# Expert tiles in eight buffers with a two-row bias product, and the two expert layers joined in the last three turns instead of ahead of them

## The chip, the cores and the metric

One core of one Trainium2 chip runs the whole program. The time is device microseconds of one execution. TensorE is called PE here, with PEld for its weight loads; VectorE is DVE, ScalarE is ACT, GpSimd is POOL, SyncE is SP. PE, DVE and ACT reach the PSUM banks; all of them, and the DMA engines, reach SBUF.

## The reference, cut to what matters

Tokens of 32 sequences (196 image patches, 77 text rows, width 256) go through two blocks: attention with a low-rank feed-forward layer, then retention with a layer of eight experts. The change touches the last step, where each token takes one expert:

```python
xt = x.reshape(-1, Dq)                                  # 32 * 273 rows of 256
logits = xt @ gate_w + gate_b
idx = jnp.argmax(logits, axis=-1)
all_out = jnp.einsum('td,edh->teh', xt, expert_w) + expert_b[None]   # 8 experts, 256 -> 512
onehot = jax.nn.one_hot(idx, expert_w.shape[0], dtype=x.dtype)
sel = jnp.einsum('te,teh->th', onehot, all_out)
out = sel @ out_w + out_b                               # 512 -> 256, added to the residual
```

There is nothing nonlinear between an expert's matrix and `out_w`, so both kernels multiply the two first (one 256 x 256 matrix and one bias row for each expert) and then send each token through one matrix.

## The kernel before, in words

The program has three stages, each a block in which the five engines run their own streams and meet at a barrier at the end.

**Stage 1** embeds the patches: 49 blocks of 128 patches, each 18 products of 128x256 on PE (L214), split into high and low halves by ACT and DVE, stored to `h_img`. ACT and POOL then split the weights into halves (`split_hi`, L282, and `split_lo`, L186) in two rounds, since `wo`, `v1`, `rwq` and `rwk` are loaded over the places of the first round (`second_loads`, L197, waited for by `second_in`). Beside that PE joins the expert layers: for each expert `ewT` (512 KB, a transposed expert matrix) is loaded by SP in two buffers, PE makes two products of four 128x256 f32 matmuls (L231), DVE writes the high and the low half (L271, L273) and ACT stores both to `moe_dram` (L322). The biases follow (L235, L277).

**Stage 2** is a software pipeline over turns i = -1 ... 34. In a turn five parts of different sequences run side by side: E (projection of i + 1), A (attention of i), F (rest of the first block, i - 1), R (retention, i - 2), O (output of retention, gate and placing of rows, i - 3). Turns 4 to 29 are one loop; the others are written out. The turns from 32 on have no A: turn 32 has F, R, O, turn 33 has R and O, turn 34 only O. What stands in which order in a turn is written out by hand for each engine in its own `turn` (SP L484, POOL L560, ACT L697, DVE L937, PE L1257). Four PSUM banks are shared by all products that are not scores or weighted values: `USES` (L422) lists the products in PE's order with the part and the bank of each. PE waits with `free` until the earlier use of a bank has been read, readers wait with `full` and count the bank free with `y_free`. Scores have banks 0 and 1 (`S_BANK`), which nothing else uses.

At the end of O each token's row (its sum of residual and retention, its normed value, its number) is written to the region of its expert in the DRAM tensor `rows`.

**Stage 3** takes those rows in 76 tiles of 128 rows of one expert each. SP first loads the joined matrices (two of 2 MB, L1446) and eight bias rows (L1448), writes a block of empty rows behind each expert's region (L1450 to L1454), and DVE works out the place and the expert of each tile (L1491 to L1537). Then for tile t:

- SP waits until buffer t mod 4 has been sent, reads the place into a register (L1460) and loads 258 KB (L1461)
- PE transposes the normed half (two of 128x128, L1567); ACT writes the high half (L1485), DVE the low one (L1541)
- PE makes six 128x256 products in the one-pass type fp32r (L1576: high by high, high by low, low by high, two halves each) and adds the bias as a product of a row of ones with the expert's bias row, in f32 (L1577)
- DVE adds the residual (L1546), and POOL scatters the 128 rows to `out` by their numbers (L1471)

PE transposes tile t + 1 before the products of tile t. `tile` has four buffers; `x_hi`, `x_lo` and the PSUM banks of both steps have two.

Of the kernel before, what the change touches and what calls it, by code (L numbers as in the profile page):

```python
# [38 lines left out]
def build(nc, xT, txt, consts, w, out):  # L39
    ctx = ExitStack()  # L40
    with ctx:
# [7 lines left out]
        moe_dram = nc.dram_tensor("moe_dram", (2, P, 2, NE, D), F32, kind="Internal").ap()  # L49
# [56 lines left out]
        with stage1:  # L106
# [22 lines left out]
            ewT = sb1("ewT", [P, 2, 4, D])  # L129
            moe = [sb1(f"fused_{n}", [P, 2, 2, D], F32R) for n in ("hi", "lo")]  # L130
            ebT = sb1("ebT", [P, 4, NE])
            ow = sb1("ow", [P, 4, D])
            ob = sb1("ob", [NE, D])
            tok_w_in, patch_in, const_in = sem("tok_w_in"), [sem(f"patch_in{k}") for k in range(EB)], sem("const_in")
            second_in, moe_out = sem("second_in"), [sem(f"moe_out{k}") for k in range(2)]
            w_hi, w_lo, patch_hi_done, patch_lo_done = (sem(n) for n in ("w_hi", "w_lo", "patch_hi_done", "patch_lo_done"))
            emb_ps, emb_saved, emb_out = sem("emb_ps"), sem("emb_saved"), [sem(f"emb_out{k}") for k in range(EB)]
            expert_in, ew_in = sem("expert_in"), [sem(f"ew_in{k}") for k in range(2)]
            fuse_ps, fuse_hi, fuse_saved = (sem(n) for n in ("fuse_ps", "fuse_hi", "fuse_saved"))
# [26 lines left out]
            def _(sp):  # L166
# [35 lines left out]
            def _(pe):  # L202
# [20 lines left out]
                pe.wait_ge(expert_in, 48)  # L223
                pe.wait_ge(emb_saved, TOK_BLOCKS)
                for n in range(2 * NE):
                    e, kd = n // 2, n % 2
                    pe.wait_ge(ew_in[e % 2], 16 * (e // 2) + 16)
                    if n >= 4:
                        pe.wait_ge(fuse_saved, n - 3)
                    for t in range(4):  # L230
                        mm = nc.tensor.matmul(psum[n % 4][:, 0:D], ewT[:, e % 2, t, kd * P:(kd + 1) * P], ow[:, t, :],  # L231
                                              start=(t == 0), stop=(t == 3))
                    mm.then_inc(fuse_ps, 1)
                for t in range(4):
                    mm = nc.tensor.matmul(psum[4][0:NE, 0:D], ebT[:, t, :], ow[:, t, :], start=(t == 0), stop=(t == 3))  # L235
                mm.then_inc(fuse_ps, 1)

            @block.vector
            def _(dve):
# [25 lines left out]
                for n in range(2 * NE):  # L265
                    dve.wait_ge(fuse_ps, n + 1)
                    e, kd = n // 2, n % 2
                    if e >= 2 and kd == 0:

                        dve.wait_ge(moe_out[e % 2], 32 * (e // 2))  # L270
# [61 lines left out]
        with stage2:  # L332
# [171 lines left out]
            def _(pool):  # L504
# [55 lines left out]
                def turn(i, L, E, A, F, R, O):  # L560
# [3 lines left out]
                    if F:  # L564
                        attention_lo(a, 8)
# [1098 lines left out]
```

## Time and profile before

| | us |
|---|---|
| runs | 2956.19, 2958.07, 2960.7 |
| median | 2958.07 |
| profiled execution, its own time | 2953.21 |
| its span | 2951.3 |
| stage 1 (to the first instruction of stage 2) | 189.4 |
| stage 2 | 189.4 to 2636.2 |
| stage 3 before the first transpose | 2636.2 to 2661.4 |
| stage 3, tile loop to the last residual sum | 2661.4 to 2941.3 |
| after it, to the end | 10.0 |

The profile is read by stage. The share of busy time over the whole span (PE 93%, DVE 61%, ACT 41%, POOL 37%) mixes the stages: the turns of stage 2 take four fifths of the span and hide what the last 300 us look like.

### The profile page before, as it was taken

To read this page: it belongs to the slowest core of one execution; us is meant where nothing else is said; L and a number is where in the kernel's file an instruction comes from. 1 tells how busy PE (TensorE), PEld (TensorE's weight loads), DVE (VectorE), ACT (ScalarE), POOL (GpSimd) and SP (SyncE) were. 2 spreads that over 40 slices of the span, in tenths; PEclk is the share of its full clock that TensorE was granted. 3 is DMA by queue.
4 is the path that set the end of the run, shared out by engine and by line. 5 is a ranking of instruction groups with operands and counts; after the bars stand their busy time and mean duration, and the time that the engine had idled before them with its cause. 6 is when DMAs were issued, how large, how long until landed. Compare 5 with 4: busy or idle time off the path is not lost. (4 is left out here: it accounts for less than half of the span.)

```text
span 2951.3 us, 64884 instructions
## 1 busy us (share of the span) xinstructions
PE 2737.3 (93%) x23826; PEld 2197.4 (74%) x23827; DVE 1793.0 (61%) x3818; ACT 1203.9 (41%) x2407; POOL 1079.6 (37%) x1321
## 2 busy tenths in 40 slices
PE   7968999999999999999999999999999998837887
PEld 7847787777777777777778877777777786625555
DVE  4535677777777667677776677777777766432222
ACT  3325544444444444444444444444444443201110
POOL 3134344444444444444443344444444433212222
PEclk9979999999999999999999999999999998855555
DMA  8540000000000000000000000000000000033332
GB/s 275 175 130 6 13 21 21 19 19 19 19 19 19 19 19 19 19 19 19 19 19 19 19 19 19 19 19 19 20 19 20 19 17 16 13 108 102 105 105 83
DMA packets 78256, 123.09 MB, mean 42 GB/s; under 512 B 14813, under 2 KB 51432, under 8 KB 77936
## 3 DMA queue, kind: packets, MB, share of 16 engines
q1 hardware_dynamic: 50192, 77.77, 9.0%
q0 software_dynamic: 16288, 33.28, 3.2%
q10 hardware_dynamic: 11712, 11.17, 1.1%
q8 instruction: 43, 0.70, 0.1%
q14 instruction: 21, 0.17, 0.0%
HBM read 73.21 MB, written 40.99 MB: 39 GB/s over the span
## 5 line engine op out<-in xcount | busy, mean ns | idle before, releaser
L852 DVE RECIPROCAL den<-banks 128x256 f32<-128x256 f32 (+1 forms) x288 | 478.9, 1663 | 84.6 <-PE banks L1123 80.9
L530 POOL TENSOR_TENSOR probs<-probs,tri 128x512 f32<-128x512 f32 x256 | 326.9, 1282 | 449.9 <-ACT probs L639 449.9
L637 ACT ACTIVATE probs<-banks 128x768 f32<-128x768 f32 x256 | 207.1, 809 | 399.1 <-PE banks L1123 222.4
L557 POOL TENSOR_TENSOR ot_lo<-ot_f,ot_hi 128x256 fp32r<-128x256 f32 x256 | 177.0, 691 | 303.7 <-ACT ot_hi L646 302.0
L882 DVE TENSOR_TENSOR rs_sb<-banks,tri 128x512 f32<-128x512 f32 x256 | 162.0, 685 | 191.7 <-PE banks L1139 191.6
L1096 PE MATMUL banks<-qt,kt 64*128 64x256 f32 (+1 forms) x2048 | 236.7, 349 | 2.9 <-ACT probs L637 2.8
L1123 PE MATMUL banks<-probs,v 128*64 128x256 f32 (+1 forms) x2048 | 224.1, 340 | 6.1 <-POOL probs L530 5.8
L639 ACT ACTIVATE probs<-probs 128x768 f32<-128x768 f32 x256 | 215.9, 843 | 7.5
L1096 PEld LDWEIGHTS banks<-qt,kt 64*128 64x128 f32 x2048 | 176.0, 186 | 52.0 <-issue 23.3
L1123 PE MATMUL banks<-probs,ones 128*64 128x256 f32 (+1 forms) x2048 | 212.1, 328 | 0.0
L1123 PEld LDWEIGHTS banks<-probs,v 128*64 128x64 f32 x2048 | 127.0, 137 | 77.8 <-issue 24.7
L846 DVE TENSOR_TENSOR xt_lo<-banks,xt_hi 128x273 fp32r<-128x273 f32 x192 | 84.8, 443 | 163.7 <-ACT xt_hi L616 155.7
L655 ACT ACTIVATE gelu<-banks,b 128x274 f32<-128x274 f32 x256 | 112.0, 487 | 142.5 <-PE banks L1062 142.0
L1123 PEld LDWEIGHTS banks<-probs,ones 128*64 128x64 f32 x2048 | 139.7, 138 | 37.8 <-issue 1.3
L1062 PE MATMUL banks<-xt_hi,wq_hi 128*128 128x274 f32 x512 | 160.7, 314 | 2.2 <-DVE xt_lo L846 1.0
L1471 POOL DMA_INDIRECT out_rows<-tile x76 | 74.9, 985 | 232.1 <-DVE tile L1546 226.5
L1062 PE MATMUL banks<-ot_hi,wo_hi 128*128 128x274 f32 x512 | 152.0, 297 | 0.2 <-POOL ot_lo L557 0.2
L1062 PE MATMUL banks<-xt_lo,wq_hi 128*128 128x274 f32 x512 | 149.9, 293 | 0.0
L1062 PE MATMUL banks<-xt_hi,wq_lo 128*128 128x274 f32 x512 | 149.7, 292 | 0.0
L1062 PE MATMUL banks<-ot_hi,wo_lo 128*128 128x274 f32 x512 | 148.4, 290 | 0.0
L1062 PE MATMUL banks<-ot_lo,wo_hi 128*128 128x274 f32 x512 | 147.8, 289 | 0.0
L507 POOL TENSOR_TENSOR ln_ve<-ln_mv,eps 128x3 f32<-128x3 f32 x128 | 24.8, 194 | 334.2 <-DVE ln_mv L804 334.1
(298 smaller groups left out, 7131.3 us busy)
## 6 DMA issues: line engine op xcount, KB each, us to landing
tile<-rows SPq DMA_DIRECT2D x76, 258.0 KB, 2.7
patch<-patches SPq DMA_DIRECT2D x49, 384.0 KB, 4.4
row<-h SPq DMA_DIRECT2D x32, 256.0 KB
h_img<-emb ACTq DMA_DIRECT2D x49, 128.0 KB, 3.3
ewT<-w_ewT SPq DMA_DIRECT2D x8, 512.0 KB, 3.7
h_in<-h_img SPq DMA_DIRECT2D x32, 128.0 KB
h<-h_img SPq DMA_DIRECT2D x32, 128.0 KB
rows<-pad SPq DMA_DIRECT2D x9, 258.0 KB, 6.4
```

The lines of the kernel that those rows point to most:

```text
L530: nc.gpsimd.tensor_tensor(diag, diag, tri[:, None, None, :].to_broadcast([P, 2, 2, P]), ALU.mult).then_inc(prob_done, 1)
L557: nc.gpsimd.tensor_tensor(ot[1][:, u, 0:QM], ot_f[:, k % 2, :], ot[0][:, u, 0:QM].bitcast(F32), ALU.subtract)\
L637: nc.scalar.activation(probs[:, u % 2, :, :], banks[:, 0:2, 0:SW], ACT.Tanh, scale=HD ** -0.5 / CAP).then_inc(cap_done, 1)
L639: nc.scalar.activation(probs[:, u % 2, :, :], probs[:, u % 2, :, :], ACT.Exp, scale=CAP).then_inc(exp_done, 1)
L655: nc.scalar.activation(gelu[:, m, :], Y[BANK[f"f{m}"]][:, 0:SP], ACT.Gelu_apprx_tanh, bias=b1[:, m:m + 1]).then_inc(y_free[BANK[f"f{m}"]], 1)
L846: nc.vector.tensor_tensor(xt[n][1][:, k, 0:S], Y[bank][:, 0:S], xt[n][0][:, k, 0:S].bitcast(F32), ALU.subtract)\
L852: nc.vector.reciprocal(den[:, k % 2, 0:w], OD_BANK[k % 2][:, w:2 * w]).then_inc(inv_done, 1)
L882: nc.vector.tensor_tensor(rs_sb[c][:, u % 4, :, :, :], Y[bank].rearrange("p (m e q) -> p m e q", m=2, e=2), tri[:, None, None, :].to_broad ...
L1062: last = mm(dst, x, y, start=(t == 0), stop=(t == len(pairs) - 1))
L1096: last = mm(S_BANK[e][:, lo:hi], kt[s:s + 64, j, t:t + P], qt[s:s + 64, u, t:QM], start=True, stop=True)
L1123: last = mm(bank[64 * e:64 * e + 64, o + c * P:o + QM], ones[:, :] if o else v[:, c, 2 * j + e, :], probs[:, u % 2, e, 0:QM] if c == 0 els ...
L1471: nc.gpsimd.indirect_dma_start(out[:, :], bass.IndirectOffsetOnAxis(ap=tile[:, k, 2 * D:2 * D + 1].bitcast(U32), axis=0), tile[:, k, 0:D], ...
```

## The change

Three things change together.

**The joined expert matrices are made in stage 2.** Stage 1 loses all of it, `moe_dram` is gone. In turns 32, 33 and 34 each engine has up to six places (`fuse`, `fuse_high`, `fuse_low`) in which it does the next of 17 products: two for each expert and the biases as the last. They use the score banks, and lie in SBUF where nothing is read any more: `ewT` in `qt`, `ow` in `probs`, the results in `wq` (high halves) and `wo` (low halves), which stage 3 reads directly. ACT issues the loads, the first five in turn 32 once the attention is over.

**Order and banks of a turn are new.** `USES` and the `turn` functions of all engines are another list; where PE waited for several readers of one bank it now waits for the last of them (`ready`).

**Stage 3** has eight tile buffers instead of four and four of everything that had two; PE transposes two tiles ahead; the loops are written out. The tables are made with one tile in each partition instead of 76 in a row. The empty rows are issued by SP and ACT, four experts each. The bias rows are split into halves, copied by ACT in 16 small transfers into two partitions, and the bias is one fp32r product of two rows.

```diff
@@ stage 1, SP and ACT @@
-                for e in range(NE):
-                    if e >= 2:
-                        sp.wait_ge(fuse_ps, 2 * e - 2)
-                    sp.dma_start(ewT[:, e % 2], w["ewT"][e]).then_inc(ew_in[e % 2], 16)
...
-                for e in range(NE):
-                    act.wait_ge(fuse_saved, 2 * e + 2)
-                    for half_, m in enumerate(moe):
-                        act.dma_start(moe_dram[half_, :, :, e, :], m[:, e % 2].bitcast(F32)).then_inc(moe_out[e % 2], 16)
@@ stage 2, the banks of a turn @@
-                    ("q5", "E", 3), ("rpv0", "R", 1), ("rs4", "R", 3), ("rs5", "R", 2), ("rs6", "R", 0), ("rs7", "R", 1), ("u2", "F", 3),
+                    ("rs4", "R", 0), ("rs5", "R", 3), ("rs6", "R", 2), ("rs7", "R", 1), ("f6", "F", 3), ("f7", "F", 0), ("u2", "F", 0),
@@ stage 2, new @@
+            moe = [[columns(t, "p a b -> p (a b)") for t in x] for x in (wq, wo)]
+            def spare(i, n):
+                if isinstance(i, int) and i >= B and SPARE * (i - B) + n <= 2 * NE:
+                    return SPARE * (i - B) + n
+                return None
...
+                def fuse_high(i, n):
...
+                    if n == 0:
+                        act.wait_ge(score_ps, 9 * B)
+                        act.wait_ge(pv_ps, 9 * B)
+                        act.dma_start(ow, w["ow"]).then_inc(other_in, 16)
+                        for k in range(2):
+                            act.dma_start(ewT[k], w["ewT"][k]).then_inc(ew_in[k], 16)
+                        act.dma_start(ebT, w["ebT"]).then_inc(other_in, 16)
+                        act.dma_start(ob, w["ob"]).then_inc(other_in, 16)
+                    if n < 2 * NE:
+                        act.wait_ge(fuse_ps, n + 1)
+                        nc.scalar.activation(moe[0][kd][:, e * D:(e + 1) * D], S_BANK[n % 2][:, 0:D], ACT.Copy).then_inc(fuse_hi, 1)
+                        if kd and e + 2 < NE:
+                            act.dma_start(ewT[e % 2], w["ewT"][e + 2]).then_inc(ew_in[e % 2], 16)
...
+                def fuse(i, n):
...
+                    if n == 0:
+                        pe.wait_ge(other_in, 48)
+                        pe.wait_ge(cap_done, 9 * B)
+                    if n >= 2:
+                        pe.wait_ge(fuse_saved, n - 1)
+                    if n < 2 * NE:
+                        pe.wait_ge(ew_in[e % 2], 16 * (e // 2) + 16)
+                        for t in range(4):
+                            last = mm(S_BANK[n % 2][:, 0:D], ewT[e % 2][:, t, kd * P:(kd + 1) * P], ow[:, t, :], start=(t == 0), stop=(t == 3))
@@ stage 2, PE's turn, around the first place @@
                     if F:
                         turn_back(i)
+                    if O:
+                        fuse(i, 0)
+                        fuse(i, 1)
@@ stage 3 @@
-            tile = sb3("tile", [P, 4, ROW])
-            x_hi = sb3("x_hi", [P, 2, 2, P], F32R)
+            DEPTH = 8
+            tile = sb3("tile", [P, DEPTH, ROW])
+            x_hi = sb3("x_hi", [P, 4, 2, P], F32R)
...
+                for half_ in range(2):
+                    for e in range(NE):
+                        act.dma_start(bias[half_:half_ + 1, e * D:(e + 1) * D].bitcast(F32), bias_half[half_][e:e + 1, :].bitcast(F32)).then_inc(bias_in, 16)
...
-                    mm(OB[k % 2][:, 0:D], one[0:1, :], bias[0:1, bass.ds(column, D)], start=False, stop=True).then_inc(out_ps, 1)
+                    mm(OB[t % 4][:, 0:D], one_r[:, :], bias[:, bass.ds(column, D)], start=False, stop=True).then_inc(out_ps, 1)
...
+                turn_x(0)
+                turn_x(1)
+                for t in range(TILES):
+                    if t + 2 < TILES:
+                        turn_x(t + 2)
+                    experts(t)
```

Three places show how instructions move. The first is PE in stage 3, from the last products of one tile to the first wait of the next; a semaphore or a register is named behind what waits for it. Before:

```order
L1576 MATMUL banks<-moe_lo,x_hi 128x256
L1576 MATMUL banks<-moe_hi,x_lo 128x256 x2
L1577 REGISTER_ALU
L1577 MATMUL banks<-bias,one 128x256
L1580 TENSOR_LOAD column_i
L1580 ISA x2
L1567 MATMUL banks<-ident,tile 128x128 [waits lo_done,tile_in2]
L1567 MATMUL banks<-ident,tile 128x128
L1576 ISA [waits out_done,lo_done]
```

After, with the joined matrices in `wq` and `wo`:

```order
L1627 MATMUL banks<-wo_lo,x_hi 128x256
L1627 MATMUL banks<-wq_hi,x_lo 128x256
L1627 MATMUL banks<-wq_lo,x_lo 128x256
L1630 REGISTER_ALU
L1630 MATMUL banks<-bias,one_r 128x256
L1618 MATMUL banks<-ident,tile 128x128 [waits lo_done,tile_in3]
L1618 MATMUL banks<-ident,tile 128x128
L1622 TENSOR_LOAD column_i
L1622 ISA x2
L1627 ISA [waits out_done,lo_done]
```

The bias product changes its type, and the read of the tile's expert number (`column_i`) moves behind the transposes, which belong to the tile after next instead of the next.

The second place is PE in turn 32, behind the transposes of the attention output (`xt`). Before, the retention values follow at once:

```order
L1196 MATMUL banks<-ident,xt 128x128 [waits y_free1]
L1196 MATMUL banks<-ident,xt 128x128 x3
L1196 MATMUL banks<-ident,xt 17x128 [waits y_free2]
L1196 MATMUL banks<-ident,xt 17x128
L1062 MATMUL banks<-rwv_hi,xt_hi 128x256 [waits y_free3]
```

After, the first two of the 17 products stand ahead of them (`ewT` lies in `qt`, `ow` in `probs`):

```order
L1233 MATMUL banks<-ident,xt 128x128 [waits y_free0]
L1233 MATMUL banks<-ident,xt 128x128 x3
L1233 MATMUL banks<-ident,xt 17x128 [waits y_free1]
L1233 MATMUL banks<-ident,xt 17x128
L1273 MATMUL banks<-probs,qt 128x256 [waits ew_in0,cap_done,other_in]
L1273 MATMUL banks<-probs,qt 128x256 x3
L1273 MATMUL banks<-probs,qt 128x256 [waits ew_in0]
L1273 MATMUL banks<-probs,qt 128x256 x3
L1101 MATMUL banks<-rwv_hi,xt_hi 128x256 [waits y_free2]
```

They wait for loads that ACT issues in the same turn.

The third place is PE in the loop of turns 4 to 29, around the second four retention score products (`rs4` to `rs7`, out of `rq` and `rk`). Before, the product `u2` (from `gelu`) follows:

```order
L1139 MATMUL banks<-rq,rk 128x256 [waits y_free2,y_free3]
L1139 MATMUL banks<-rq,rk 128x256 x3
L1045 REGISTER_ALU
L1139 MATMUL banks<-rq,rk 128x256 [waits y_free1,y_free0]
L1139 MATMUL banks<-rq,rk 128x256 x3
L1045 REGISTER_ALU [waits y_free0]
L1216 MATMUL banks<-gelu,u 64x274 [waits y_free3]
```

After, `f6` and `f7` (from `pt`) follow:

```order
L1178 MATMUL banks<-rq,rk 128x256 [waits y_free3,y_free0]
L1178 MATMUL banks<-rq,rk 128x256 x3
L1076 REGISTER_ALU
L1178 MATMUL banks<-rq,rk 128x256 [waits y_free1,y_free2]
L1178 MATMUL banks<-rq,rk 128x256 x3
L1101 MATMUL banks<-pt,v_hi 128x274 [waits y_free3]
L1101 MATMUL banks<-pt,v_lo 128x274
L1076 REGISTER_ALU
L1101 MATMUL banks<-pt,v_hi 128x274 [waits y_free0]
```

`u2` took the bank of `rs4`, the first of the four that DVE reads; `f6` takes the bank of `rs5`, the second.

## Rows read from the trace of the kernel before

**Rows 1.** Stretches: us, busy us and count by engine, clock, DMA share, GB/s.

```profile
138.00:189.40 51.40, 33.23 (x136) 26.19 (x135) 13.81 (x33) 7.68 (x9) 24.62 (x20) 0.83 0.60 187
...
330.00:2430.00 2100.00, 2075.72 (x19722) 1674.41 (x19720) 1463.87 (x3096) 1007.67 (x2038) 851.74 (x1052) 1.00 0.06 19
...
2507.90:2636.20 128.30, 87.60 (x637) 67.14 (x637) 53.23 (x165) 18.43 (x45) 25.23 (x36) 0.75 0.06 19
2636.20:2661.40 25.20, 0.00 (x0) 0.00 (x0) 6.87 (x26) 0.00 (x0) 0.20 (x1) 0.50 0.81 273
2661.40:2672.10 10.70, 9.87 (x32) 6.80 (x32) 2.55 (x6) 1.54 (x4) 2.01 (x2) 0.50 0.32 89
2672.10:2941.30 269.20, 226.01 (x728) 157.69 (x728) 61.64 (x146) 27.68 (x72) 71.87 (x73) 0.50 0.36 103
```

**Rows 2.** The chain that ended last: first bias product, then one round of four tiles.

```profile
2664.84 1.15 PE banks L1577 x2
...
2743.92 0.73 issue
2744.65 3.81 DMA out_rows<-tile
...
2749.26 2.77 DMA tile<-rows
...
2752.08 0.69 PE banks L1567 x2
2752.76 1.28 PE banks L1576 x6
2754.04 1.15 PE banks L1577 x2
2755.19 0.62 PE banks L1567 x2
...
2758.27 0.44 DVE tile L1546
```

**Rows 3.** Timeline, end of stage 1: start, us, engine, line, operation, [idle before].

```profile
162.66 1.91 ACT L282 ACTIVATE wo_hi<-wq_f 128x2048 fp32r<-128x2048 f32 x1 [20.76 <-DMA wv_f<-w_rwk]
...
172.66 1.27 POOL L186 TENSOR_TENSOR rwk_lo<-wv_f,rwk_hi 128x512 fp32r<-128x512 f32 x1
...
189.38 0.33 SPq L475 DMA_DIRECT2D h_in<-h_img  x1
```

**Rows 4.** Timeline, SP's issues at the start of stage 3.

```profile
2637.17 5.17 SPq L1448 DMA_DIRECT2D bias<-moe_b  x8
...
2644.02 9.98 SPq L1454 DMA_DIRECT2D rows<-pad  x8
```

**Rows 5.** Timeline, PE: joining products at full clock, then waits in turns 33, 34.

```profile
181.02 3.72 PE L231 MATMUL banks<-ow,ewT 128*128 128x256 f32 x16 [0.26 <-DMA ewT<-w_ewT]
...
2567.49 0.69 PE L1056 MATMUL banks<-ident,xn 128*128 128x128 f32 x2 [4.30 <-DVE xn L809]
...
2610.09 4.46 PE L1253 MATMUL banks<-wout,ct 128*128 128x256 f32 x12 [3.47 <-ACT ct L688]
```

**Rows 6.** DMA issues: KB each, median us to landing.

```profile
ewT<-w_ewT SPq DMA_DIRECT2D x8, 512.0 KB, 3.7
```

**Rows 7.** Timeline of one loop turn: PE's four score products, DVE's four masks.

```profile
1532.15 1.80 PE L1139 MATMUL banks<-rq,rk 32*128 32x256 f32 x16
...
1533.31 2.48 DVE L882 TENSOR_TENSOR rs_sb<-banks,tri 128x512 f32<-128x512 f32 x4 [3.93 <-PE banks L1139]
```

**Rows 8.** Timeline, POOL: two scatters without a wait between them.

```profile
2628.79 1.04 POOL L547 DMA_INDIRECT rows<-row,spot_u  x1 [0.17 <-issue]
2630.14 0.97 POOL L547 DMA_INDIRECT rows<-row,spot_u  x1 [0.31 <-issue]
```

**Rows 9.** Two stretches of stage 1, PE alone: busy, granted clock, DMA share, GB/s.

```profile
46.00:49.00 3.00, 0.99 (x8) 1.00 0.44 165
49.00:53.50 4.50, 4.50 (x27) 0.62 0.74 230
```

More of the change, by code:

```diff
@@ L1045, in free, with ready @@
                         pe.wait_ge(y_free[BANK[name]], k)
+                def ready(i, uses, own=None):
+                    t = i if isinstance(i, int) else 4
+                    for bank in range(4):
+                        of_bank = [u for u in uses if BANK[u] == bank]
+                        if of_bank and (own is None or BANK[own] != bank):
+                            read(pe, max(of_bank, key=lambda u: earlier[t, u]), i)
                 def filled(last, name):
@@ L1421, in build @@
-            padded, tile_in = sem3("padded"), [sem3(f"tile_in{k}") for k in range(4)]
+            passed = sb3("passed", [P, NE])
+            expert = sb3("expert", [P, 1])
+            since = sb3("since", [P, 1])
+            place_i = sb3("place_i", [P, 1], I32)
+            column_i = sb3("column_i", [P, 1], I32)
+            DEPTH = 8
+            tile = sb3("tile", [P, DEPTH, ROW])
+            x_hi = sb3("x_hi", [P, 4, 2, P], F32R)
+            x_lo = sb3("x_lo", [P, 4, 2, P], F32R)
+            bias_in, pad_done, ends_done, numbers_done, tables_done = (sem3(n) for n in ("bias_in", "pad_done", "ends_done", "numbers_done", "tables_done"))
@@ L1451, in _ @@
                 sp.wait_ge(ends_done, 1)
-                for e in range(NE):
-                    end = sp.value_load(ends_i[0:1, e:e + 1], min_val=0, max_val=NE * REGION)
-                    sp.dma_start(rows[bass.ds(end, P), :], pad[:, :]).then_inc(padded, 16)
+                for e in range(4):
+                    pad_end(sp, e)
                 sp.wait_ge(tables_done, 1)
                 sp.wait_ge(padded, 16 * (NE + 1))
-                def load(g, k):
-                    later(sp, out_sent[k], 16 * g)
-                    first = sp.value_load(place_i[0:1, bass.ds(4 * g + k, 1)], min_val=0, max_val=NE * REGION)
-                    sp.dma_start(tile[:, k, :], rows[bass.ds(first, P), :]).then_inc(tile_in[k], 16)
@@ L1463, in _ @@
-                tiles(sp, load)
+                for t in range(TILES):
+                    later(sp, out_sent[t % DEPTH], 16 * (t // DEPTH))
+                    first = sp.value_load(place_i[t:t + 1, 0:1], min_val=0, max_val=NE * REGION)
+                    sp.dma_start(tile[:, t % DEPTH, :], rows[bass.ds(first, P), :]).then_inc(tile_in[t % DEPTH], 16)
             @block.gpsimd
             def _(pool):
-                nc.gpsimd.iota(number[:, :], [[1, TILES]], base=0, channel_multiplier=0, allow_small_or_imprecise_dtypes=True).then_inc(numbers_done, 1)
@@ L1485, in high @@
-                    nc.scalar.activation(x_hi[:, k % 2, :, :], XB[k % 2][:, 0:2 * P].rearrange("p (c t) -> p c t", c=2), ACT.Copy).then_inc(hi_done, 1)
-                tiles(act, high)
+                    later(act, out_ps, t - 3)
+                    nc.scalar.activation(x_hi[:, t % 4, :, :], XB[t % 4][:, 0:2 * P].rearrange("p (c t) -> p c t", c=2), ACT.Copy).then_inc(hi_done, 1)
             @block.vector
```

530 lines of the change are left out of this document (268 added, 262 removed), and 16 rows, old and new, of the table USES.

## The prediction

> **What bounds the kernel now.** Read the stretches first [rows 1], since the shares of the whole span mix three stages. From 330 to 2430 us PE is busy 2075.7 of 2100 us at a granted clock of 1.00: the turns are bound by PE, which the change gives the same products. From 2672.1 to 2941.3 (73 tiles, 3.69 us each) PE is busy 226 of 269 us, but at 0.50, the lower of its two levels (1.2 GHz), and no other engine is above 27%. The chain that ended last [rows 2] says why. One round runs: the add of the second tile of a round, 0.73 us to POOL's issue, 3.81 us until the scatter has landed, 0.80 us until SP has issued the load into that buffer (2748.46 to 2749.26), 2.77 us until it has landed, then the transposes and products of two tiles back to back (0.69 + 1.28 + 1.15 and 0.62 + 1.28 + 1.15), 0.44 for the add. That is four tiles in 14.8 us, 7.4 of it in two transfers: four buffers are too few. Where tiles are there, one takes PE 0.62 + 1.28 + 1.15 = 3.05 us. Ahead of the loop stand 25 us in which PE does nothing [rows 1]: SP issues, and the 4 MB of joined matrices are on the queues. At the end of stage 1, POOL's last split ends at 173.9 and stage 2 begins at 189.4 [rows 3]: the joining of the expert layers is what ends last there.
>
> **The change part by part.** The sum is made against the profiled execution (2953.2 us); the median of the runs, 2958.1, is 4.9 above it, and the saving is taken from the median.
>
> *The loop's PE work.* The two transposes (0.62) and six products (1.28) stay. The bias product in f32 costs 1.15; as fp32r with 256 columns it is one more of the six, 1.28 / 6 = 0.21. So 2.11 us a tile at the low clock.
>
> *The loop's supply.* With eight buffers the round of one buffer is 0.44 + 0.73 + 3.81 + 0.80 + 2.77 (add, issue, scatter, SP, load) + 0.69 + 1.49 (its transposes and products) = 10.7 us, and two more tiles, since PE transposes two ahead. 10.7 + 2T = 8T gives T = 1.79: less than 2.11, so PE bounds. POOL's scatters without a wait are 1.35 us apart [rows 8]. The DMA share of 0.36 at 3.69 us a tile is 1.33 us of all engines per tile, 0.63 of 2.11. DVE has two operations of 0.42 (61.64 for 146 [rows 1]), ACT one of 0.38 (27.68 for 72). All are under 2.11. The tile loop from the first to the last sum then shrinks, for the 75 tiles after the first, from 2941.3 - 2666.0 = 275.3 [rows 2] to 75 x 2.11 = 158.3 us: **-117**.
>
> *The start of stage 3.* The matrices' loads are gone. What is late next is ACT: it now issues four of the eight blocks of empty rows (9.98 / 8 = 1.25 each on SP [rows 4], 5.0) and behind them 16 small bias copies (5.17 / 8 = 0.65 each for the same rows on SP, 10.3), and only then may write its first high half. From about 2638, 2 us behind the barrier, that is 2653; with the halves and six products the first tile's bias would be added at 2655 to 2656, against 2666.0 now. The empty rows end on SP at about 2643, land some 3 us later, and the first tiles are in SBUF by 2651, beside ACT's issues. **-10**; -14 if ACT issues one in 0.4 us, -7 if the last bias copy lands late.
>
> *Stage 1.* The joining goes, and POOL's splits end last. If nothing else moved, stage 2 would begin some 1 us behind 173.9, that is 14.5 earlier. But the splits themselves wait for the second loads, which land at 162.66 [rows 3] while the expert matrices and the stores to DRAM share the queues (share 0.60 from 138 to 189 [rows 1]); without those I take them 4.5 earlier: **-19** (14.5 to 20).
>
> *The last three turns.* 17 products of four f32 matmuls come back. One costs 3.72 / 2 = 1.86 at full clock and 4.46 x 8 / 12 = 3.0 at half [rows 5]. PE is idle 40.7 of 128 us there [rows 1], in waits such as 4.30 and 3.47 us [rows 5], so what counts is where they stand. In turn 32 the first waits for five loads that ACT issues after its copy of the attention output: issuing them takes some 2 us and a 512 KB load lands in 3.7 [rows 6], 1.5 MB at once in more; PE reaches the product about 1 us after that copy. That is a wait of 5 us with ret_values, rk1 and the rest of the turn queued behind it on PE and ACT, and then two products at 1.86 to 3.0, about 10 us, less 2 of waits that fall away. The third and fourth cost 3, the last two stand in idle time. Turn 32: +11. Turn 33: two products between `rk0` and `rv01` +3, the others in waits for masks and means +1. Turn 34: two products, 3.7 to 6.0 us, into the gap in which DVE and POOL norm the rows (about 4.3) and one beside the choice of the expert: +3. **+18**, with 10 (all later ones hidden) and 27 (half clock throughout, loads late) as ends.
>
> *The turns.* The products are the same, so a turn changes by its waits. PE is idle 24.3 us in the 26 loop turns and some two more [rows 1], 0.85 a turn; that is the most there is to win. Against it stands the one place that I find worse: `f6` now takes the bank of `rs5`. The four masks take 0.62 each from 1533.31, so the second ends at 1534.55, and PE is through with its scores at 1533.95 [rows 7]: 0.6 us a turn, where `u2` needed only the first mask (1533.93). The new places of the softening behind `at1`, and of the score products behind that, are tight too (within 0.1 us by their durations). I take **0**, between -20 and +20.
>
> Sum: -117 - 10 - 19 + 18 + 0 = **-128**: 2953 to 2825 in the profile, 2958 to 2830 in the median. Nothing in it is within 0.2% (6 us), about what a measurement of this kernel can tell from no change.
>
> **The rivals.**
>
> *The clock rises in the tile loop.* In the one dense stretch of this loop, 2661.4 to 2672.1, PE was busy 9.87 of 10.7 us and the clock stayed at 0.50 [rows 1]. Speaking for a rise: of those 3.05 us a tile only 1.28 were products with all rows, 1.15 had one row; now it is 1.28 of 2.11, with no waits for tiles between. At full clock PE needs half of 2.11, 1.06, and the supply bounds: 10.7 less 1.1 is 9.6, T = 1.61; with transfers a quarter slower, as they would be at a share of 0.8, 1.9. That is 38 to 16 us less: **2792 to 2814**. Against its lasting: PE would be idle a third of the time, and in stage 1 two idle us of three (busy 0.99 of 3.00) were followed by a fall, 0.62 on average while PE was busy all of 4.5 us [rows 9].
> The Trainium skill (TensorE: Matmul & The Clock Gate, Part 1: The HAM clock gate) says that the low clock is the resting state and that sustained matmul work releases it; Part 4 adds that transposes don't count as such. By that rule the new loop would run at 2.4 GHz, and the time would be this rival's. The dense stretch does not bear the plain form of it out.
>
> *The transfers bound the loop.* With twice the traffic a scatter and a load may take longer than 3.81 and 2.77. To bound the loop above 2.11 the round must pass 6 x 2.11 = 12.7 us, the transfers 9.4 instead of 7.4. At half as long again (T = 2.4) the time is 22 higher: **2852**.
>
> *The bias product is not cheap or the order of PE's register read costs.* `column_i` is now read behind the transposes, with the products queued behind it. If a tile stays at 3.05 us when it is dense, 75 x 0.94 = 70 us are missing: **2900**. It speaks against it that the read stood in the same queue before and PE had no idle time in dense tiles.
>
> *Slower than before: the new order makes PE wait in every turn long enough that its clock falls.* The place is the bank and softening chain above (`at1`, softening 3, scores 4, or `rs5`, `f6`). With about 30 turns it takes 128 / 30 = 4.3 us a turn to use up the gain: not the 0.6 us above, but a wait of some 2 us, followed by as much work at half speed. At 5 us a turn: **2980**. Against it: by the durations no place in the turn is over 1 us late.
>
> **How the numbers follow.** Forecast, 2815 to 2845 by the ends of turns, stage 1 and last turns: 0.52. Clock up: 0.30. Transfers: 0.09. A tile at 3.05 or a turn 1 to 3 us longer: 0.07. Slower: 0.02. The likeliest is 2830. The range leaves out most of the last two and the edge of the clock's case: 2794 to 2856. Faster by over 0.2% 0.97, within 0.01, slower 0.02.
>
> **What would show it.** Stage 2 begins near 170; between loop turns the same line recurs within 0.5 us of the old distance; DVE's second retention mask ends PE's wait for `f6`. In turn 32 PE's first joining product (L1273) waits about 5 us for the load of `ewT`. The first transposes of stage 3 stand some 5 to 8 us earlier, and the first high half (ACT) follows the bias copies. In the loop PE's products follow each other every 2.1 us at 0.50 with no wait for `tile<-rows`, and the clock row of the last 160 us says which of the first two cases it is. It is wrong if the loop shows waits for DMA at 0.50, if the distance of two turns grows by over 1 us, or if the stage after the last turn takes longer than 25 us to its first tile.

## The result, and the profile after

The changed kernel takes 2777.0 us (median of four runs, 2774.5 to 2779.9) against 2958.9 for the kernel before: a ratio of 0.9386, with a 95% interval of 0.937 to 0.9403. I forecast 2830, with a range that began at 2794. The direction was right, the gain too small by 53 us.

The first view of after is the table of stretches, with the columns of [rows 1]. The first row is the long stretch of turns, the second one loop turn, the third the last turns (from the first scatter of turn 31 to the last one of turn 34), the fourth stage 3 ahead of its first transpose, the fifth the tile loop, the last three are pieces of that loop.

```profile
330.00:2430.00 2100.00, 2076.67 (x19924) 1693.78 (x19920) 1395.83 (x3132) 1012.84 (x2054) 850.87 (x1065) 1.00 0.06 19
1499.02:1571.60 72.58, 71.85 (x697) 58.60 (x689) 48.42 (x109) 35.02 (x71) 29.54 (x38) 1.00 0.06 19
2440.50:2594.50 154.00, 128.84 (x943) 98.45 (x936) 71.73 (x208) 30.53 (x73) 32.60 (x46) 0.87 0.16 52
2599.40:2613.80 14.40, 0.01 (x1) 0.04 (x1) 4.38 (x28) 0.00 (x0) 0.09 (x1) 0.50 0.62 190
2618.00:2766.00 148.00, 132.70 (x669) 102.06 (x667) 62.42 (x147) 28.00 (x73) 71.81 (x73) 0.82 0.66 188
2664.00:2676.00 12.00, 12.00 (x47) 9.68 (x46) 3.82 (x9) 1.79 (x5) 4.91 (x5) 0.50 0.71 198
2680.00:2684.00 4.00, 4.00 (x27) 3.21 (x26) 2.47 (x6) 1.15 (x3) 2.89 (x3) 1.00 0.71 186
2684.00:2688.00 4.00, 2.99 (x18) 2.02 (x17) 1.71 (x5) 0.77 (x2) 1.97 (x2) 1.00 0.87 257
```

Two things are to be seen. In the 2100 us of turns PE is as busy as before (2076.67, 2075.72 in [rows 1]) but does 202 matmuls more: the turns are shorter and the profile's busy time does not show it. And the tile loop is neither at one clock nor at the other: 0.82 on average, with 12 us at 0.50, a few at 1.00 without a wait, a few at 1.00 with a quarter of the time idle.

The same tile at the two clocks, in the timeline of PE (start, duration, engine, line, operation):

```profile
2672.10 0.58 PE L1630 MATMUL banks<-bias,one_r 2*128 x1
2672.61 0.69 PE L1618 MATMUL banks<-ident,tile 128*128 128x128 f32 x2
2672.95 0.56 PE L1627 MATMUL banks<-wq_hi,x_hi 128*128 x1
...
2674.16 0.41 PE L1627 MATMUL banks<-wq_lo,x_lo 128*128 x1
2674.51 0.58 PE L1630 MATMUL banks<-bias,one_r 2*128 x1
2675.01 0.69 PE L1618 MATMUL banks<-ident,tile 128*128 128x128 f32 x2
```

```profile
2627.23 0.38 PE L1630 MATMUL banks<-bias,one_r 2*128 x1
2627.54 0.44 PE L1618 MATMUL banks<-ident,tile 128*128 128x128 f32 x2
2627.73 0.36 PE L1627 MATMUL banks<-wq_hi,x_hi 128*128 x1
...
2628.61 0.38 PE L1630 MATMUL banks<-bias,one_r 2*128 x1
```

From bias product to bias product it is 2.41 us at the low clock and 1.38 at the full one.

The profiled execution took 2779.9 us, 173.3 less than the one of before (2953.2); the medians are 181.9 apart. Where the 173.3 went, each piece between the same two events in both traces:

| piece | before | after | difference | forecast |
|---|---|---|---|---|
| stage 1 (to SP's first load of stage 2) | 189.4 | 175.1 | -14.3 | -19 |
| to the first scatter (turn 3) | 238.5 | 235.3 | -3.2 | 0 |
| 27 turns, to the first scatter of turn 30 | 1982.5 | 1959.6 | -22.9 | 0 |
| last turns, to stage 3 | 225.9 | 229.5 | +3.6 | +18 |
| stage 3, to the first bias product | 28.6 | 19.3 | -9.3 | -10 |
| from there to the last sum | 276.5 | 149.5 | -127 | -117 |

### The profile page after: what moved, and what is told of

Read it like the earlier page. It is cut to its first block and busy times, and to the rows that moved or that the text cites. A ratio compares the mean times of both kernels' runs of the same rounds, so it can differ in the third digit from the quotient of the medians.

```text
span 2778.0 us, 64121 instructions
## 1 busy us (share of the span) xinstructions
PE 2602.9 (94%) x23750; PEld 2128.0 (77%) x23750; DVE 1700.6 (61%) x3804; ACT 1205.7 (43%) x2423; POOL 1068.3 (38%) x1321
## 5 line engine op out<-in xcount | busy, mean ns | idle before, releaser
L620 ACT ACTIVATE qt<-banks 128x274 f32<-128x274 f32 x256 | 101.7, 397 | 230.8 <-PE banks L1101 230.8
L620 ACT ACTIVATE xt<-banks 128x274 f32<-128x274 f32 x64 | 25.7, 402 | 395.9 <-PE banks L1101 395.9
```

The source lines that it names most:

```text
L620: nc.scalar.activation(dst, Y[BANK[name]][:, 0:SP], ACT.Copy).then_inc(y_free[BANK[name]], 1)
```

## Experiments

All of them start from the changed kernel unless their text says otherwise; each is compared with the kernel before on the same chip (2952.9 to 2957.1 there).

### The three parts, one after another

`turns` is the kernel before with the new `USES` and `turn` functions, `join_back` has the new stage 3 as well, and only the joining is still where it was:

```diff
@@ spare(), in both @@
-                if isinstance(i, int) and i >= B and SPARE * (i - B) + n <= 2 * NE:
+                if False and isinstance(i, int) and i >= B and SPARE * (i - B) + n <= 2 * NE:
@@ stage 3 of join_back, SP @@
+                for half_ in range(2):
+                    for k in range(2):
+                        sp.dma_start(moe[half_][k].bitcast(F32), moe_dram[half_, :, k].rearrange("p e d -> p (e d)")).then_inc(moe_in, 16)
```

> The kernel before with the new order and banks of a turn alone: joining in stage 1 and its stage 3 as before. Theory A: the order by itself makes a loop turn shorter, 73.31 to 72.58 us, by fewer changes of product shape on PE (94 places a turn where the kind of product changes, 18.03 us, against 92 and 17.07) and not by shorter waits (0.83 and 0.72 us a turn). 28 turns give -20.4, the first turns -3, the turns 31 and 34 another -6: 2929 to 2936. Rival B: the turn became shorter through something that left stage 1 or came with stage 3; then a loop turn stays at 73.3 and the time at 2957 to 2960. Rival C: the order only pays beside the joining, the last turns get longer without it: loop turns 72.58, but 2940.

> The changed kernel with the joining of the expert layers back in stage 1 and the joined matrices loaded from DRAM at the start of stage 3 (4 MB): new order and new stage 3 stay. Theory A (the moved joining is worth little): stage 1 14.3 us longer, the first tile some 8 us later behind the 4 MB, the last turns 9 us shorter without the 17 products: 2777 + 14 + 8 - 9 = 2790. Tile loop as in the changed kernel, about 150 us, with the clock going up and down. Rival B (the joined matrices from SBUF matter for the tile loop too): the loop is over 10 us longer, 2805 or more. Rival C (the last turns are the cost of the change): last turns 18 us shorter as I forecast, 2781.

Measured: `turns` 2925.7 us (0.9899 of before, 0.9875 to 0.9923), `join_back` 2804.3 (0.9474, 0.9449 to 0.9499). So the order alone is worth 31 us, the new stage 3 another 121, the moved joining the last 27. For `turns` theory A has the loop turn right, 72.58 us, and the time lies 3 us below its 2929 to 2936. For `join_back` the time is B's, but not B's reason: the loop is as in the changed kernel (151 us). A was 14 us too low in two places: the first bias product comes 10.8 us later behind the 4 MB, and the last turns are 2 us longer than with the joining in them, where I had them 9 shorter. Moving the joining is worth 14 us in stage 1, 11 at the start of stage 3 and 2 in between. The stretch of the last turns in `turns`, in `join_back` and in the kernel before:

```profile
2454.40:2604.50 150.10, 105.86 (x813) 78.67 (x805) 66.92 (x192) 25.45 (x57) 32.69 (x46) 0.75 0.06 21
```

```profile
2454.50:2610.30 155.80, 111.63 (x813) 82.51 (x806) 67.01 (x192) 25.45 (x57) 32.69 (x46) 0.73 0.06 21
```

```profile
2484.60:2631.40 146.80, 107.42 (x845) 80.15 (x843) 68.06 (x194) 26.01 (x59) 32.71 (x45) 0.77 0.06 22
```

The first two run the same 813 matmuls and differ by 5.7 us; the granted clock differs too. The changed kernel runs 943 in 154.0 us, at 0.87: 130 matmuls more take it between the two.

### How much of the joining is hidden

`join_twice` computes every product of the joining twice, the first result being overwritten:

```diff
-                        for t in range(4):
+                        for t in (*range(4), *range(4)):
                             last = mm(S_BANK[n % 2][:, 0:D], ewT[e % 2][:, t, kd * P:(kd + 1) * P], ow[:, t, :], start=(t == 0), stop=(t == 3))
```

> The changed kernel with each of the 16 matrix products of the joining computed twice in the last three turns (the first result is overwritten): 64 more f32 matmuls of 256 columns, 16 x 1.86 = 30 us of PE's time at the full clock. Theory A (the last turns have PE idle, and work in the gaps keeps the clock at 1.00, which pays part of it back): the stretch from the first scatter of turn 31 to that of turn 34, 151.4 us now, grows by 8 to 16 us, clock above 0.87: 2785 to 2793. Rival B (products that stand in PE's queue lie on the path in full): 30 us or more, 2807 and up. Rival C (all hidden): under 4 us, 2779.

Measured: 2799.5 us (0.9474, 0.9456 to 0.9491), 22.5 more than the changed kernel, between A and B. The same stretch:

```profile
2439.10:2612.80 173.70, 149.98 (x1072) 120.24 (x1065) 71.95 (x208) 30.37 (x73) 32.58 (x46) 0.92 0.14 46
```

From the first scatter of turn 31 to that of turn 34 it is 147.5 us in `turns`, 153.1 in `join_back`, 151.4 in the changed kernel and 171.1 here: the first 30 us of PE's work put into these turns made them at most 4 us longer, the second 30 us 20 longer. The gaps are used up after the first; the clock rose further, from 0.87 to 0.92. The six other traces with the same last turns as the changed kernel (`depth4`, `depth12`, `extra3` and the three of the bias product) have 148.0 to 150.2 us there, so some 3 us of any such difference come and go between executions.

### What a change of the kind of product costs

`zero_wide` and `zero_narrow` put one product more into each of the eight query projections of a turn, over 128 rows and over 64. Zeros are added, so sums stay as they are:

```diff
+            zeros_r = sb2("zeros_r", [P, P], F32R)
@@ features() @@
+                    if name[0] == "q":
@@ zero_wide @@
+                        pairs[3:3] = [(zeros_r[:, :], x[0][:, 0, :])]
@@ zero_narrow @@
+                        pairs[3:3] = [(zeros_r[0:64, :], x[0][0:64, 0, :])]
```

> The changed kernel with one product more in each of the eight query projections of a turn, in the middle of the six that are there: 128 rows of zeros by 274 columns, so the sums stay what they are. Both theories: 8 x 0.127 = 1.0 us more in a turn, loop turn 72.58 to 73.6, 2777 to about 2810. It is the measure for the next kernel.

> The same with a product over 64 rows instead of 128 in each place: the same number of columns, but the kind of product changes twice. Theory A (a change of kind costs PE time that no wait shows): where the kind changes from 128 rows to 64 and back the starts are 219 and 202 ns apart instead of 127 each, so 8 x (219 + 202 - 2 x 127) = 1.34 us more in a turn than with the wide product, loop turn 74.9, time some 40 us above it. Rival B (changes are free, the shorter turn of the changed kernel comes from shorter waits): as the wide one within 0.2 us a turn.

Measured: 2812.4 us (0.9523) and 2918.4 (0.9882), a loop turn of 73.62 and of 76.67 us. The wide product costs what was expected, 0.13 us. The narrow one costs 3.05 / 8 = 0.38 us more, over twice what theory A read out of the intervals (0.17). The timeline of PE in `zero_narrow` shows what I had left out:

```profile
1213.33 0.29 PE L1103 MATMUL banks<-xt_hi,wq_lo 128*128 128x274 f32 x1
1213.56 0.39 PE L1103 MATMUL banks<-xt_hi,zeros_r 64*128 64x274 f32 x1
1213.88 0.39 PE L1103 MATMUL banks<-xt_hi,wq_hi 128*128 128x274 f32 x1
1214.11 0.29 PE L1103 MATMUL banks<-xt_lo,wq_hi 128*128 128x274 f32 x1
```

Starts are 0.13 us apart without a change. Here they are 0.23 into the narrow product, 0.32 out of it, 0.23 behind the first one after: all of it counted as PE busy. So rival B falls, and here a pair of changes costs 0.4 us that no wait shows. The Trainium skill (TensorEngine Tiling (Array Packing), Key Properties) states that a change of tiling mode drains TensorE; these rows agree and give the size.

The traces of before and after can be sorted by this. The 689 steps from one product's start to the next in a loop turn fall into those where the rows or columns that the product uses change, and the others. In the kernel before 69 steps have a change and take 14.82 us, and 620 have none and take 58.50. After, 66 take 14.12 and 623 take 58.46. So 0.70 of the 0.73 us lie at the changes of shape. PE's idle time does not explain it: 0.83 us of the one turn (73.31 less 72.48) and 0.73 of the other, of which 0.66 and 0.72 stand at such changes. Three changes fewer at 0.1 to 0.2 us are 0.3 to 0.6 us. How the rest divides between changes that became cheaper and waits too short to be shown as idle stays open.

### The one wait that was forecast

```diff
-                    ... ("rs7", "R", 1), ("f6", "F", 3), ("f7", "F", 0), ("u2", "F", 0),
+                    ... ("rs7", "R", 1), ("f6", "F", 0), ("f7", "F", 3), ("u2", "F", 0),
```

> The changed kernel with the banks of f6 and f7 exchanged: f6 in bank 0, which rs4's mask frees, f7 in bank 3, which rs5's frees 0.6 us later. Theory A (the one wait in a turn, 0.72 us for rs5's mask, is pure loss): a loop turn falls by 0.6, 72.58 to 72.0, 2777 to 2760. Rival B (PE meets the next late thing at once: u2's operand, rs8's bank, or f7): the wait reappears, 2772 to 2779.

Measured: 2767.2 us (0.9366, 0.9348 to 0.9385), a loop turn of 72.33. In the view of PE's waits over five turns the changed kernel has this row, in microseconds, times and longest, and `f6bank` has none:

```profile
PE banks L1101 <- DVE rs_sb L897: 3.6, 5, 0.7
```

0.6 us of waiting left the place, and 0.25 us left the turn. The starts within the products of `f6` and `f7` became 0.34 us longer in sum: `f7` now waits for the mask, in pieces too small for this view. Between A and B.

### Four, twelve and sixteen buffers

The edit is `DEPTH = 4`, `DEPTH = 12`, and for `depth16_f6` `DEPTH = 16` with the banks above.

> The changed kernel with four tile buffers instead of eight, everything else as changed. Theory A (the round of a buffer bounds, the cheap bias product alone brings little): a tile stays at 3.3 to 3.9 us with PE waiting for tile<-rows, clock 0.50 throughout: 2777 + 76 x 1.6 = 2900 (2875 to 2925). Rival B (the bias product was the larger part of the gain): about 2.4 to 3.0 us a tile, 2810 to 2855.

> The changed kernel with twelve tile buffers. In the changed kernel the loop goes between 1.38 us a tile (PE without waits at the full clock) and 2.41 (without waits at the low clock), with waits for tiles between, after which the clock falls. Theory A: the waits come from the round of a buffer, and the clock falls because of the waits. With twelve buffers they go, the clock stays at 1.00 after its first rise, a tile takes 1.4 to 1.5 us (PE 1.38, POOL's issues 1.37 apart): loop 150 to about 115 us, 2740 to 2748. Rival B: at 1.4 us a tile the queues are full (0.39 MB a tile is 280 GB/s), transfers get longer, the loop takes 1.7 to 1.8 us a tile: 2757 to 2765, clock still falling at times. Rival C: the clock falls for another reason than PE's waits: no change, 2775 to 2780.

> Both finds together, with sixteen tile buffers: the banks of f6 and f7 exchanged (2777 to 2767) and more buffers (2777 to 2745 with twelve). Theory A (the gains add up; with sixteen buffers PE at the full clock bounds, 1.38 us a tile where twelve gave 1.54): 2745 - 10 - 75 x 0.12 = 2726. Rival B (at 1.54 us a tile the transfers bound, not the number of buffers: DMA share 0.85): the loop stays at 117 us, 2735. Rival C (more transfers in flight take longer each): above 2738.

Measured: 3009.2 us with four (1.0176, 1.0139 to 1.0213), 2744.6 with twelve (0.9281, 0.9261 to 0.9301), 2733.9 for `depth16_f6` (0.9254, 0.924 to 0.9268). Stretches of the three loops:

```profile
2640.00:2900.00 260.00, 144.71 (x459) 98.28 (x459) 42.83 (x101) 19.53 (x51) 50.11 (x51) 0.50 0.27 77
```

```profile
2628.00:2728.00 100.00, 99.39 (x594) 75.70 (x593) 55.95 (x133) 25.37 (x66) 64.87 (x66) 1.00 0.82 246
```

```profile
2625.00:2715.00 90.00, 89.36 (x528) 67.51 (x528) 49.70 (x117) 22.46 (x59) 57.62 (x59) 1.00 0.79 238
```

With four, both theories were too low: the kernel is slower than before, by 1.8% in two runs. PE transposes two tiles ahead and so holds two of the four buffers. The forecast's own equation for a round, with 4 in place of 8, gives 10.7 + 2T = 4T, T = 5.35; measured are 377 us for 75 tiles, 5.03. With twelve, theory A holds: the clock rises once and stays, 117.6 us for the loop, 1.57 a tile. With sixteen the loop stays at 116.3, so the time is rival B's (2735): the number of buffers no longer bounds. What does was not told apart. DMA is busy to 0.8; POOL issues a scatter every 1.5 us and rarely waits for a sum (six times in the 90 us); PE is shown busy for 89.4 of 90 us, though a tile took it 1.38 us at this clock and takes 1.5 here, in pauses too short to be shown as idle.

### More work on PE

`extra3` adds three useless products of full rows to each tile, into the unused half of the bank:

```diff
                     later(pe, out_done, t - 3)
+                    for n in range(3):
+                        mm(OB[t % 4][:, D:2 * D], x_lo[:, t % 4, n % 2, :], moe[0][n % 2][:, bass.ds(column, D)], start=True, stop=True)
```

> The changed kernel (eight buffers) with three useless 128x256 products more in every tile of the last stage, into an unused half of the bank. PE's work per tile: 1.38 to 1.73 us at the full clock, 2.41 to 3.05 at the low one. Theory A (the waits for tiles let the clock fall, and the falls cost more than the waits): with less waiting the clock stays up longer, the loop keeps to 1.75 to 1.9 us a tile, 131 to 143 us instead of 150: 2758 to 2770, faster with more work. Rival B (supply alone sets the mean pace, the clock is only its image): loop within 3 us of 150, 2777. Rival C (the clock falls at the same places whatever PE does): at about half of the time at each level 0.5 x 0.35 + 0.5 x 0.64 = 0.5 us a tile more, 2815.

Measured: 2777.4 us (0.9394, 0.9372 to 0.9416), as much as without them.

```profile
2618.00:2766.00 148.00, 139.66 (x887) 114.25 (x886) 61.94 (x146) 27.64 (x72) 71.83 (x75) 0.96 0.64 183
```

218 matmuls more in the same 148 us as above, at 0.96 instead of 0.82. By time this is rival B. But the clock was not an image of supply: it rose with PE's work, as A had it, and what it gave went into the useless products.

### The bias product

```diff
@@ bias_f32 @@
-                    mm(OB[t % 4][:, 0:D], one_r[:, :], bias[:, bass.ds(column, D)], start=False, stop=True).then_inc(out_ps, 1)
+                    mm(OB[t % 4][:, 0:D], one[0:1, :], bias[0:1, bass.ds(column, D)], start=False, stop=True).then_inc(out_ps, 1)
@@ bias_f32_rows: bias and one over 128 partitions, rows 1 to 127 of bias cleared @@
+                nc.vector.memset(bias[:, :], 0.0).then_inc(bias_split, 1)
...
+                    mm(OB[t % 4][:, 0:D], one[:, :], bias[:, bass.ds(column, D)], start=False, stop=True).then_inc(out_ps, 1)
```

`bias_f32_extra3` is `bias_f32` with the three useless products.

> The changed kernel with the bias as before: one product of one row in f32 (eight bias copies into one row instead of sixteen into two), eight buffers and everything else as changed. Per tile PE then needs 3.05 us at the low clock (as in the dense tiles of the kernel before) instead of 2.41, and some 1.7 at the full one instead of 1.38. Theory A (with eight buffers the round of a buffer sets the pace, and PE's extra work only fills waits and keeps the clock up, as with the three useless products): within 5 us of 2777. Rival B (my forecast's view: PE at the low clock bounds the loop): 75 x (3.05 - 1.99) = 80 us more, 2855. Rival C (the clock goes up and down as before, each tile dearer by its level): 75 x 0.5 = 37 more, 2814.

> As the last kernel with the f32 bias (eight buffers, 3.05 us a tile, clock 0.50 for the whole loop, 2859), but the product is over 128 rows, 127 of them zeros, instead of one: the same type, the same columns, the same 1.15 us at the low clock. Clearing the rows costs DVE some 2 us at the start. Theory A (a product of one row counts for little toward the clock, busy as PE is with it): the clock rises and stays mostly at 1.00, a tile takes 1.7 to 2.0 us, 2775 to 2790. Rival B (f32 products in the loop, or PE's time as such, keep the clock down): 3.05 us a tile at 0.50, 2859 to 2862.

> The one-row f32 bias product stays, and each tile gets three useless 128x256 products of full rows more, 0.64 us of PE's time at the low clock: without any rise 3.69 us a tile. Theory A (what counts for the clock is the part of PE's time that goes to products of full rows, 1.28 of 3.05 us without and 1.92 of 3.69 with them, where the changed kernel has 1.28 of 2.41): the clock rises, a tile takes 2.0 to 2.2 us at 1.00, 2785 to 2810, faster with more work than without (2859). Rival B (the one-row product keeps the clock down whatever stands beside it): 2859 + 75 x 0.64 = 2907.

Measured: `bias_f32` 2858.9 us (0.9669, 0.9653 to 0.9686), `bias_f32_rows` 2770.3 (0.9376, 0.9359 to 0.9392). `bias_f32_extra3` took 2902.8, 2903.3 and 2907.0 us in three runs and 2786.4 in a fourth; the mean clock of the whole was 0.93 in the three and 0.977 in that one. The stretches, in this order (the third of a run of 2903):

```profile
2640.00:2840.00 200.00, 200.00 (x659) 142.88 (x658) 56.10 (x132) 25.34 (x66) 64.31 (x66) 0.50 0.45 125
```

```profile
2640.00:2720.00 80.00, 70.18 (x433) 54.48 (x432) 36.51 (x86) 16.49 (x43) 42.85 (x44) 1.00 0.73 210
```

```profile
2640.00:2840.00 200.00, 200.00 (x707) 152.25 (x705) 46.13 (x109) 20.68 (x54) 53.06 (x54) 0.50 0.37 106
```

With the one-row product PE is busy in 200 of 200 us and the clock stays at 0.50 to the end: 3.05 us a tile, rival B, the view of my forecast. The same product over 128 rows, of the same type and length, gives 1.00, with PE idle an eighth of the time; that is theory A, 5 us below its range. So it is neither the type nor PE's being busy. In the timeline of PE the two bias products look alike, but for the clock and the rows (1 and 128 ahead of the star):

```profile
2703.01 1.22 PE L1629 MATMUL banks<-bias,one 1*128 x2
```

```profile
2641.73 0.59 PE L1630 MATMUL banks<-bias,one 128*128 x2
```

`bias_f32_extra3` came out both ways: 2786.4 us lies in theory A's range, the other three runs at rival B's 2907, 117 us apart with the same instructions. So the part of PE's time in full-row products does not decide alone, as I had worded it: that part is as large there (1.92 of 3.69 us) as in the changed kernel (1.28 of 2.41), whose clock rose in every run, and here it rose in one of four. Nor does the one-row product keep the clock down whatever stands beside it. What decides between the two outcomes stays open; the stretch above is of one of the three slower runs.

## Why the forecast was too slow

Between the profiled executions I forecast 128 us and 173.3 were gained. The 45 us that were missing are the turns (22.9 and the 3.2 before them), the last turns (14) and the tile loop (10), less 5 that I had too many in stage 1 and at the start of stage 3. The first two, 40 us, are more than the 36 between the forecast and the lower end of the range. Another 9 us of the 53 come from the executions: that of before lay 5.7 us below its median, that of after 2.9 above.

**The tile loop (-127, forecast -117): two errors that nearly cancel.** The step that failed is "So 2.11 us a tile at the low clock". First, its term for the bias product, 0.21, is 0.50 (2674.51 to 2675.01): the sixth of a run of equal products is no price for one of another shape that stands between two kinds. Transposes and products are 1.90 us from start to start in both kernels, so a tile at the low clock is 2.41. Held to the end, the loop would have been 75 x 2.41 = 181 us. Second, the low clock was taken for granted. It rose, and the loop took 149.5. That the term was only 10 us off is luck. The rival with the rising clock had the mechanism and its limit (at the full clock the buffers' round bounds, and PE waits), but not the size: it had 1.61 to 1.9 us a tile, measured are 149.5 / 75 = 1.99, with the clock up for part of the loop only. Its 2792 to 2814 lie above the measured time because they carry the other terms of the sum.

My evidence against the rise was the dense stretch of before, 9.87 of 10.7 us busy at 0.50 [rows 1]. The reading took every busy microsecond for the same: 1.15 of 3.05 us there were the one-row product, and `bias_f32` shows that with it the clock stays down for the whole loop. I had named exactly this share in the rival's favour and did not trust it. The rule that I had cited there, from the Trainium skill (TensorE: Matmul & The Clock Gate, Part 1: The HAM clock gate), that sustained matmul work releases the low clock, agrees with `bias_f32_rows` and not with `bias_f32` (PE busy in 200 of 200 us at 0.50).

That is also why the cheap bias product mattered: 2858.9 less 2777.0 is 82 us, while its own saving at the low clock is 76 x 0.65 = 49. The rest is the clock. The new stage 3 without it (`bias_f32`: eight buffers and what came with them) takes the loop from 276.5 to 229.5 us.

**The supply.** 10.7 + 2T = 8T was right in kind: `depth4` came within 7% of it. At the full clock PE waits for tiles with eight buffers (in the view of waits from 2618 to 2766: us, times, longest), and with twelve, from 2628 to 2728, this row is absent:

```profile
PE banks L1618 <- DMA tile<-rows: 5.8, 8, 1.4
```

The loops of eight and of twelve buffers, from the first bias product to the last sum:

```profile
2618.74:2768.23 149.49, 133.69 (x672) 102.79 (x672) 63.27 (x149) 28.00 (x73) 73.40 (x75) 0.83 0.65 185
2615.79:2733.42 117.63, 116.44 (x673) 89.19 (x672) 63.20 (x149) 28.06 (x73) 73.34 (x75) 0.96 0.79 235
```

Of the 32 us between them 14.6 are PE's idle time (15.8 and 1.2 us) and the other 17 its busy time, which is longer at the low clock: 0.83 is 51 us at 0.50, 0.96 is 9. The rival that had transfers bound at the low clock did not occur. (The 7.4 us that I gave to two transfers in a round are 3.81 + 2.77 = 6.6 and SP's 0.80 between them; the round of 10.7 has each once.)

**The turns (-26, forecast 0).** The step that failed is "The products are the same, so a turn changes by its waits. [...] that is the most there is to win". Order changes PE's own time too, by what it costs to go from one shape of product to another: 0.70 of the 0.73 us a turn lie at such changes. Both traces have about 0.8 us idle in a turn, and `turns` shows the shorter turn without any other part of the change. The wait for `f6` that I did forecast (0.6) is there with 0.72, as DVE's second mask. The sign that I gave, a turn within 0.5 us of the old one, failed. I had looked for what the order makes wait and not counted how often it changes the kind of product. Two of the turns of before took 74.8 us instead of 73.3, 2.9 us of the 22.9. At the start of each the granted clock fell to 0.50 for about 3 us, though PE had been as busy before as everywhere in the turns; why it fell stays open. The first of the two:

```profile
1589.40:1599.40 10.00, 9.84 (x78) 7.88 (x77) 7.10 (x13) 6.56 (x13) 4.26 (x5) 1.00 0.00 0
1599.50:1602.80 3.30, 3.30 (x16) 3.30 (x15) 2.87 (x8) 1.24 (x3) 1.78 (x3) 0.50 0.08 33
```

In the first turns another 3.2 us are saved, which I had not looked at.

**The last turns (+3.6, forecast +18).** The wait of 5 us for the first loads came as written, though by the profile the last of them to land was `ob` and not `ewT`:

```profile
2485.41 5.41 PE L1273 MATMUL banks<-probs,qt 128*128 128x256 f32 x16 [4.94 <-DMA v<-w_ob]
```

The step that failed is the counting of the products behind it as additional time at 1.86 to 3.0 us. PE was idle a quarter of the time in these turns of before, at 0.77; with work in the gaps the clock over the stretch was 0.87, with twice the work 0.92. `turns`, `join_back` and `join_twice` show it from both sides. By the distance of a turn's first scatter from that of its predecessor, turn 32 got 5.8 us longer (62.9 to 68.7) where I wrote +11, turn 33 3.7 longer (46.1 to 49.8) against +4, and turn 34, for which I wrote +3, 2.3 shorter (35.16 to 32.83). Turn 31 got 3.7 shorter by the new order, as in `turns`.

**Stage 1 (-14.3, forecast -19).** The second loads ended 2.8 us earlier, not 4.5: ACT's first split behind them starts at

```profile
159.85 1.91 ACT L241 ACTIVATE wo_hi<-wq_f 128x2048 fp32r<-128x2048 f32 x1 [18.58 <-DMA wv_f<-w_rwk]
```

instead of 162.66 [rows 3]. And the 1 us between the last split and stage 2 was mis-sized: POOL ends at 171.08 and SP begins at

```profile
169.83 1.25 POOL L173 TENSOR_TENSOR rwk_lo<-wv_f,rwk_hi 128x512 fp32r<-128x512 f32 x1
...
175.07 0.34 SPq L445 DMA_DIRECT2D h_in<-h_img  x1
```

4.0 us later. What fills them stays open. The end of stage 2 has nearly the same distance (the last scatter is issued until 2595.58, stage 3 begins at 2599.35), but another reason: there SP waits for the scatter to land (in its view of waits, us, times, longest):

```profile
SPq L283 <- DMA rows<-row,spot_u: 31.5, 1, 31.5
```

**The start of stage 3 (-9.3, forecast -10)** held, with ACT's bias copies as what is late next: they end at 2615.98 and the first high half follows at once.

```profile
2610.89 5.09 ACTq L1542 DMA_DIRECT2D bias<-bias_lo  x8
2616.03 1.03 ACT L1546 ACTIVATE x_hi<-banks 128x256 fp32r<-128x256 f32 x3 [21.60 <-PE banks L1618]
```

## What to carry to other kernels

Where TensorE is dense and still at its low clock, look at which rows its products fill: here a bias product of one row that took over a third of the time cost 82 us where its length explains 49, and spreading it over 128 rows, 127 of them zeros, at the same length, brought the clock up. Where it waits, a few buffers more can pay through the clock as much as through the waits (eight to twelve: 17 and 15 us). When instructions are only reordered, count the changes of product shape and not the waits alone; and before pricing work that moves into a stretch with idle time, ask what it does to the clock there.

The best version found, `depth16_f6`, is 1.6% faster than the changed kernel by the two medians.

## What was unexpected of the hardware

- With a bias product of one row PE was busy by the profile in 200 of 200 us and the clock stayed at 0.50 in the whole loop of `bias_f32`; with the same product over 128 rows it was 1.00.
- One kernel can have two outcomes by its clock: 2903 and 2786 us for `bias_f32_extra3` (mean clock 0.93 and 0.977); and the last turns of `turns` and `join_back`, the same instructions, differ by 5.7 us.
- The clock can fall while PE is dense: twice in the loop turns of before it went to 0.50 for about 3 us, the first time behind 10 us of which PE was busy 9.84.
- One product over 64 rows between products over 128 costs 0.38 us beyond its own 0.13, all of it shown as busy.
- From POOL's last split in stage 1 to the first instruction of stage 2 it is 4.0 us, with nothing shown in between.
